# Another order of the steps on three engines: an attention recommender with three layers, values before scores in second-layer steps

### Which function is being tuned?

```python
B, F = x.shape                      # 2048, 24
E, H = 128, 2                       # dh = 64
e = emb_table[x + OFFSETS]
att = e
for l in range(3):
    Q = (att @ Wq[l]).reshape(B, F, H, dh)
    K = (att @ Wk[l]).reshape(B, F, H, dh)
    V = (att @ Wv[l]).reshape(B, F, H, dh)
    scores = jnp.einsum('bfhd,bghd->bhfg', Q, K)
    probs = jax.nn.softmax(scores, axis=-1)
    out = jnp.einsum('bhfg,bghd->bfhd', probs, V).reshape(B, F, E)
    att = out + att
att_out = att.reshape(B, F * E) @ final_w
d = e.reshape(B, F * E)
h = jax.nn.relu(d @ W1 + b1)
h = jax.nn.relu(h @ W2 + b2)
dnn_out = jax.nn.sigmoid(h @ W3 + b3)
return jax.nn.sigmoid(att_out + dnn_out)
```

### What was edited?

In second-layer steps TensorE's order becomes: product with the probabilities, first half of the values, scores, keys of head 0, keys of head 1, second half of the values (before: scores, keys 0, values, keys 1, values). ScalarE copies the first half of the values and makes the exponentials ahead of both key copies. VectorE does the residual addition and the next low part ahead of the row maxima. In last-layer steps the residual product goes ahead of the scores and its copy ahead of the next high part. The waits of a product's operands move one step up inside the loop, and a filler that shifts the program's instructions is shortened from 186 to 177 (44 matmuls of one column and one increment, where there were 46 and two).

```diff
--- before.py
+++ after.py
@@ -81,7 +81,7 @@
 
 
     HALVES = (0, 1)
-    PAGE_FILL = 186
+    PAGE_FILL = 177
 
     x_rows = x.rearrange("b f -> (b f)").rearrange("(c n p) -> n c p", c=NG // P, p=P)
     w1_v = W1.rearrange("(f e) h -> e f h", f=F)
@@ -365,11 +365,15 @@
 
         @block.tensor
         def _(pe):
-            def out_ready(i, k):
-
+            def operands_ready(i, k):
                 lay, p = at(k)
                 pe.wait_ge(blocks_done[lay], count(i, k, BLOCK_DMAS))
                 pe.wait_ge(values_copied[lay], count(i, k))
+
+            def out_ready(i, k):
+
+                if isinstance(i, int) or k % L != 1:
+                    operands_ready(i, k)
 
                 earlier = full_before(i, k)
                 if earlier and (isinstance(i, int) or k % L != 1):
@@ -410,7 +414,6 @@
                 pe.wait_ge(keys_copied[lay], count(i, k))
 
 
-
                 earlier = before(i, k)
                 if earlier and isinstance(i, int):
                     pe.wait_ge(centred_done[at(earlier[1])[0]], count(*earlier))
@@ -429,7 +432,7 @@
                 done = full_before(*back(i, k, 2))
                 pe.wait_ge(att_done[at(done[1])[0]], count(*done))
 
-            def mark_products(i, k):
+            def residual_products(i, k):
 
                 lay, p = at(k)
                 by_quad = inputs[lay][:, p, :, 0:F].rearrange("p (j q) f -> p q j f", q=QB)
@@ -437,6 +440,11 @@
                     last = nc.tensor.matmul(residual_ps[q * Q:(q + 1) * Q, :], mark_w[:, H, :],
                                             by_quad[:, q, :, :], start=True, stop=True)
                 last.then_inc(residual_done, 1)
+
+            def mark_products(i, k):
+
+                lay, p = at(k)
+                by_quad = inputs[lay][:, p, :, 0:F].rearrange("p (j q) f -> p q j f", q=QB)
                 earlier = full_before(i, k)
                 pe.wait_ge(values_copied[at(earlier[1])[0]], count(*earlier))
                 for h in range(H):
@@ -470,15 +478,20 @@
                 lay, p = at(k)
                 if part:
                     pe.wait_ge(values_half[lay], count(i, k))
-                elif k == NP - 1:
-                    pe.wait_ge(dnn_copied, times(i, 2, 2))
-                elif k % L == 1:
+                else:
+
+                    if isinstance(i, int) and lay:
+                        pe.wait_ge(att_done[lay - 1], count(i, k))
+                    elif isinstance(i, int):
+                        pe.wait_ge(e_copied, times(i, 2, p + 1))
+
                     i0, k0 = back(i, k, 1)
-                    if there(i0, k0):
+                    earlier = full_before(i, k)
+                    if k == NP - 1:
+                        pe.wait_ge(dnn_copied, times(i, 2, 2))
+                    elif k % L == 1 and there(i0, k0):
                         pe.wait_ge(marks_copied, count(i0, k0))
-                else:
-                    earlier = full_before(i, k)
-                    if earlier:
+                    elif earlier:
                         pe.wait_ge(values_copied[at(earlier[1])[0]], count(*earlier))
                 for jt in range(part * TV, (part + 1) * TV):
                     last = nc.tensor.matmul(
@@ -505,13 +518,17 @@
                 i3, k3 = back(i, k, L)
 
 
+
                 late = isinstance(i, int) and i == 0
                 if k % L and there(i3, k3) and not late:
                     out_ready(i3, k3)
-                if k % L == 1 and there(i3, k3):
+                if k % L == 1 and there(i3, k3) and not late:
                     out_product(i3, k3)
+                if k % L == 1 and there(i, k) and not late:
+                    values_product(i, k, 0)
                 if lay == LASTL and there(i, k):
                     residual_ready(i, k)
+                    residual_products(i, k)
                 if there(i1, k1):
                     scores(i1, k1)
                 if lay == LASTL and there(i, k):
@@ -522,16 +539,20 @@
                     dnn_product(i)
                 if k % L == 2 and there(i3, k3) and not late:
                     out_product(i3, k3)
+                i2, k2 = next_step(*back(i, k, L))
+                if k % L == 0 and not isinstance(i, int):
+
+                    operands_ready(i2, k2)
                 if there(i, k):
                     pe.wait_ge(low_done[lay], count(i, k))
                     keys_product(i, k, 0)
-                    if lay != LASTL and not late:
+                    if k % L == 2 and not late:
                         values_product(i, k, 0)
                     keys_product(i, k, 1)
                     if late and there(i3, k3):
                         out_ready(i3, k3)
                         out_product(i3, k3)
-                    if late:
+                    if late and lay != LASTL:
                         values_product(i, k, 0)
                     if lay != LASTL:
                         values_product(i, k, 1)
@@ -705,12 +726,13 @@
                 lay, p = at(k)
                 i1, k1 = back(i, k, 1)
                 i2, k2 = next_step(i, k)
+                late = isinstance(i, int) and i == 0
                 if there(i1, k1) and at(k1)[0] != LASTL:
                     copy_values(i1, k1, 1)
+                if lay == LASTL and there(i, k):
+                    copy_residual(i, k)
                 if there(i2, k2):
                     high_part(i2, k2)
-                if lay == LASTL and there(i, k):
-                    copy_residual(i, k)
                 if k == NP - 1 and there(i, k):
                     act.wait_ge(dnn_done, times(i, 1, 1))
                     nc.scalar.copy(h1_part[:, bass.ds(times(i, GS, 0), GS)], dnn_ps).then_inc(dnn_copied, 2)
@@ -718,21 +740,22 @@
                     i0, k0 = back(i, k, 1)
                     for s in turns(i0, k0):
                         copy_fields(i0, s)
-
-                if k % L == 1 and there(i, k):
-                    copy_keys(i, k, 0)
+                if k % L == 1 and there(i, k) and not late:
+                    copy_values(i, k, 0)
                 if there(i1, k1):
                     exponentials(i1, k1)
                 if lay == LASTL and there(i, k):
                     copy_marks(i, k)
                 for n, s in enumerate(turns(i, k)):
                     copy_rows(i, s, n)
-                if k % L != 1 and there(i, k):
+                if there(i, k):
                     copy_keys(i, k, 0)
+                if k % L == 2 and there(i, k) and not late:
+                    copy_values(i, k, 0)
                 if there(i, k):
-                    if lay != LASTL:
-                        copy_values(i, k, 0)
                     copy_keys(i, k, 1)
+                if late and lay != LASTL and there(i, k):
+                    copy_values(i, k, 0)
 
             for lay in range(L):
                 act.wait_ge(w_turned, lay + 1)
@@ -850,16 +873,21 @@
                 i1, k1 = back(i, k, 1)
                 i2, k2 = next_step(i, k)
                 i3, k3 = back(i, k, L)
+
+                if k % L == 1 and there(i3, k3):
+                    add_out(i3, k3)
+                if k % L == 1 and there(i2, k2):
+                    low_part(i2, k2)
                 if there(i1, k1):
                     centre(i1, k1)
-                if at(k3)[0] != LASTL and there(i3, k3):
+                if k % L == 2 and there(i3, k3):
                     add_out(i3, k3)
                 if there(i1, k1):
                     if at(k1)[0] == LASTL:
                         add_marks(i1, k1)
                     else:
                         norm(i1, k1)
-                if there(i2, k2):
+                if k % L != 1 and there(i2, k2):
                     low_part(i2, k2)
 
             dve.wait_ge(x_loaded, 16)
```

### What did one profiled run look like?

One profiled execution on the slowest core, in us unless ns is written; L12 is line 12 of the kernel. 1 busy time (PEld: TensorE's weight loads), 2 busy tenths in 40 slices (PEclk: granted clock), 3 DMA queues, 4 the chain that ended last, 5 costly groups with the idle time before them and its releaser, 6 DMA issues.

```text
span 1205.4 us, 64885 instructions
## 1 busy us (share of the span) xinstructions
PE 1155.0 (96%) x28475; PEld 1058.2 (88%) x28475; DVE 901.3 (75%) x1693; ACT 888.5 (74%) x1459; POOL 389.9 (32%) x424
## 2 busy tenths in 40 slices
PE   5689999999999999999999999999999999999986
PEld 5688899999999999999999999999999999999974
DVE  2368778778877777887877788787778778778864
ACT  2567777777787777778778777877877777787743
POOL 6422333432332343243234324323333432341000
PEclk9899999999999999999999999999999999999987
DMA  3111211221121121112112111211211221121110
GB/s 81 50 49 51 63 46 48 59 55 45 52 61 42 50 61 51 49 52 59 44 50 61 48 51 53 59 42 51 61 46 51 56 57 44 52 60 40 32 24 10
DMA packets 42687, 60.67 MB, mean 50 GB/s; under 512 B 18432, under 2 KB 20120, under 8 KB 42652
## 3 DMA queue, kind: packets, MB, share of 16 engines
q1 hardware_dynamic: 30364, 34.96, 11.4%
q0 software_dynamic: 12288, 25.19, 7.9%
HBM read 26.53 MB, written 0.01 MB: 22 GB/s over the span
## 4 chain that ended last, share of the span: by engine, by line
PE 95%; DVE 2%; issue 1%; ACT 1%; DMA 0%; SPq 0%; ACTq 0%
PE keys_ps L464 36%; PE values_ps L484 20%; PE scores_ps L419 15%; PE out_ps L395 12%; PE out_ps L499 4%; PE values_ps L444 3%; PE values_ps L456 2%; PE out_ps L437 2%; DMA b_sb<-in_L_rec_b_dram 0%; DVE low L810 0%; PE keys_ps L551 0%; DVE centred L785 0%; DVE row_max L780 0%; DVE probsT L829 0%; DVE probs L822 0%
## 5 line engine op out<-in xcount | busy, mean ns | idle before, releaser
L351 POOL DMA_INDIRECT rows<-in_L_rec_emb_table_dram,ids_now x384 | 368.8, 960 | 655.7 <-PE out_ps L499 556.6
L675 ACT COPY keys<-keys_ps 128x768 f32<-128x768 f32 x384 | 307.6, 801 | 134.1 <-PE keys_ps L464 133.9
L484 PE MATMUL values_ps<-wv_sb,input 128*128 128x128 f32 x2048 | 277.7, 279 | 1.5 <-ACT values L647 1.4
L484 PEld LDWEIGHTS values_ps<-wv_sb,input 128*128 128x128 f32 x2048 | 262.1, 192 | 12.6 <-ACT values L647 12.5
L464 PE MATMUL keys_ps<-high,mT_high 128*128 128x384 f32 x768 | 230.7, 382 | 13.4 <-DVE low L810 13.4
L780 DVE TENSOR_REDUCE row_max<-scores_ps 128x16 f32<-128x384 f32 x192 | 106.6, 555 | 182.8 <-PE scores_ps L419 182.8
L464 PE MATMUL keys_ps<-high,mT_low 128*128 128x384 f32 x768 | 200.0, 342 | 0.0
L464 PE MATMUL keys_ps<-low,mT_high 128*128 128x384 f32 x768 | 199.6, 342 | 0.0
L419 PE MATMUL scores_ps<-keys,input 128*32 128x48 f32 x12288 | 187.0, 208 | 6.6 <-ACT keys L675 0.6
L419 PEld LDWEIGHTS scores_ps<-keys,input 128*32 128x32 f32 x12288 | 158.0, 109 | 33.8 <-issue 18.9
L810 DVE TENSOR_TENSOR low<-input,high 128x768 fp32r<-128x768 f32 x192 | 178.5, 930 | 3.4 <-ACT high L638 3.4
(11 more groups left out here) (90 smaller groups left out, 900.3 us busy)
## 6 DMA issues: line engine op xcount, KB each, us to landing
blocks<-probsT SPq DMA_DIRECT2D x512, 64.0 KB
rows<-in_L_rec_emb_table_dram,ids_now POOLq DMA_INDIRECT x384
w_sb<-in_L_rec_W_dram SPq DMA_DIRECT2D x1, 384.0 KB
x_int<-in_r_x_dram SPq DMA_DIRECT2D x1, 192.0 KB, 2.7
wq_sb<-in_L_rec_Wq_dram SPq DMA_DIRECT2D x1, 192.0 KB
wk_sb<-in_L_rec_Wk_dram SPq DMA_DIRECT2D x1, 192.0 KB
wv_sb<-in_L_rec_Wv_dram SPq DMA_DIRECT2D x1, 192.0 KB
cst<-consts_dram SPq DMA_DIRECT2D x1, 145.5 KB, 2.5
```

The source lines that it names most:

```text
L351: nc.gpsimd.indirect_dma_start(out=rows[:, s * GPS + k, :], out_offset=None, in_=emb_table, in_offset=bass.IndirectOffsetOnAxis(ap=ids_now ...
L484: last = nc.tensor.matmul(values_ps[:, (jt % TV) * E:(jt % TV + 1) * E], inputs[lay][:, p, jt * QB:(jt + 1) * QB, :].rearrange("p b f -> p ...
L675: copied = nc.scalar.copy(keys[:, h, :, :].rearrange("p b f -> p (b f)").rearrange("p (c n) -> p c n", c=2), keys_ps[:, h, :, 0:HALF])
```

### How long did it take before?

| what | before |
|---|---|
| runs | 1207.22, 1211.66, 1211.89 us |
| profiled execution, its time / its span | 1207.24 us / 1205.4 us |
| PE (TensorE matmul) busy | 1155.0 us, 96% |
| PEld (weight load, overlaps PE) busy | 1058.2 us, 88% |
| VectorE (DVE) busy | 901.3 us, 75% |
| ScalarE (ACT) busy | 888.5 us, 74% |
| PE in the chain of waits that ends last | 95% |
| PE busy in the stretch 600 to 1100 us | 497.00 of 500 us |
| granted TensorE clock there | 1.00 |

### Did it help?

Run time went up by 3.1%.

The changed kernel takes 1247.76 us (median of four runs, 1246.35 to 1249.21) where the kernel before took 1210.2 us beside it: ratio 1.0313, 95% interval 1.0285 to 1.0341. It is slower by 37.6 us. The profiled execution has a span of 1245.0 us.

What follows compares the result with a forecast made beforehand. The prediction took TensorE to set the time in the steady loop, busy 497 of 500 us. Its terms summed as 1211.7 - 19 + 13 - 2 = 1203.7 us, forecast as 1204, between 1191 and 1221.

Steps and rivals of the forecast that it cites:

- the change acts on two: Steady loop: of TensorE's short holes between products, the change touches two, in last-layer steps and in second-layer steps.
- Last-layer steps, 0.3 us each, 19 us in all: Residual product ahead of the scores fills TensorE's wait for the key copy: 0.3 us in each of 64 steps, 19 less.
- Second-layer steps, 0.15 to 0.25 us each, 13 us lost in all: Later scores delay exponentials and key copies on ScalarE, so next scores wait: 0.15 to 0.25 us, 64 times, 13 more.
- The way to the other side: Second-layer chain of maxima, exponentials, key copies ends 0.6 us later: 38 us lost against 21 gained, about 1229; slower 0.21.
- The first and last turns, 2 us: Where keys wait for low parts in those turns, an earlier low part on VectorE may give back 2 us.

### Why was the prediction wrong?

The prediction was 1204 us, in a range of 1191 to 1221, and faster the likeliest; the kernel takes 1247.76 us, 37.6 us more than before.

**The main cause.** The change also moves TensorE's wait for the blocks of probabilities up, inside the loop, from the product that reads them to ahead of the preceding last-layer step's keys, some 2.3 us earlier. The four transfers that bring the blocks are issued one after another by one engine and land 3.9 us after the probabilities are turned (613.81 to 617.72 us in the changed kernel's chain of waits). With both waits put back and all else as changed, the last of the four landed near 610.13 us: 1.6 us ahead of the product that reads them (611.75), but 0.64 us after the start of the keys (609.49). So at the product the wait is free, and at the keys it is not; there it closes a circle from keys to landing to keys, which then sets the period. With both waits put back the kernel took 1194.2 us: the early wait costs 53.6 us, 0.92 us in each of the 58 last-layer steps of the loop. With only the values' wait early it took 1193.3 us, so it is the transfer. With both waits one product of keys later than in the change it took 1199.3 us. The early wait alone, added to the kernel before, made 1276.6 us out of 1208.3.

**The step that failed.** The prediction said that "the change acts on two" holes of TensorE, one in last-layer and one in second-layer steps, and summed only these. The moved wait, which the description of the change names, had no term. The sentence ahead of it, that "only short holes between its products can close or open", was true, but the new hole was a third one. It could have been priced from the trace before:

```profile
631.54 0.71 DVE L829 STREAM_TRANSPOSE probsT<-probs 128x512 f32<-128x512 f32 x1
...
634.83 0.60 PE L464 MATMUL keys_ps<-high,mT_high 128*128 128x384 f32 x2
...
637.10 1.15 PE L395 MATMUL out_ps<-blocks,values 64*64 64x48 f32 x64
```

The turned probabilities were done at 632.25 us, the keys of the last-layer step began at 634.83 and the product at 637.10; with the landing at 3.9 us behind the first, near 636.2 (an estimate, with the 3.9 us taken from the changed kernel), the wait is free at the product and about 1.3 us long at the keys.

The Trainium skill, "DMA: Bandwidth & Descriptors", section "Rules for kernel authors", says to issue a transfer early, compute, and wait on its semaphore late. The runs agree, with 1194.2 us for the late wait and 1247.8 us for the early one. The same page of the Trainium skill, in "Anatomy of one DMA — SWDGE (gpsimd) path", gives a fixed cost of about 2.0 us for a transfer issued by GpSimd; here the last of the four, issued by SyncE, landed 2.00 us after it was issued.

**Last-layer steps, 0.3 us each, 19 us in all.** The prediction had the scores wait for the key copy, and the residual product, put ahead of them, fill that wait with its whole 0.3 us. The direction was right, the size double what it is: with the residual product ahead of the scores as the only change the kernel took 1198.4 us, 9.9 us less. The hole was not 0.3 us wide. Before, the scores started 1.14 us after the values ahead of them (631.27 to 632.41), and such a half of the values takes up 1.09 us with scores behind it even where no copy holds these; so the key copy accounts for some 0.05 us. The residual product can start 0.99 us after the values (613.56 to 614.55 in the changed kernel) and the scores after it, 1.34 us behind the values. So 0.2 us of the 0.3 are given back at once, and the rows' transposes come 0.15 us earlier against those values (2.78 instead of 2.93 us); in 64 steps that is 9.6 of the 9.9 us.

**Second-layer steps, 0.15 to 0.25 us each, 13 us lost in all.** The prediction let the scores of such a step start later by one half of the values, and the exponentials and both key copies hold the next scores. Its centred scores "about 641.4" should be 641.6 by its own numbers (638.18, 0.8 and 2.6), and the 0.8 us for the half of the values is 1.09 with the scores behind it. Alone, without the early wait and the residual's move, the new order took 1226.2 us, 17.9 us more, and the scores waited for the key copies as forecast; the term was somewhat low. But its effect is no constant that adds up. Alone the two reorderings give +17.9 and -9.9 us; together, with the waits back, they give -14.1 us instead of +8. In the table the next scores wait for the key copies in the order alone and hardly when the residual goes first as well. The second difference is in the 64 scores products, which take 1.05 to 1.11 us to the next keys in the order alone and 0.83 to 0.99 with both; the maxima that wait for their end shift with that. Where they take longer, one hole of 0.1 to 0.25 us stands inside the group, and in every turn near the same product: behind the 33rd to 37th in the kernel before, behind the 46th or 47th in one half of a turn and the 58th to 60th in the other in the order alone, and none in most turns of the changed kernel. A fixed place in the program would fit a cost of where the instructions lie better than one of an operand; that is not shown. Every edit shifts them, and the change also shortens the filler that does so (186 to 177); as no run changes the filler alone, its part in the +17.9 and in the -14.1 us is not known. For the early wait it is no rival: added with the filler left at 186 that wait cost 68 us, and the waits are named in the trace.

Distances between starts on TensorE in us, medians over most of the half turns between 400 and 900 us, worked out from each timeline; the two numbers are the two halves of a turn, the first the one with the small dense network:

| kernel | rows' transposes to keys | scores to keys, second layer | last values to scores, second layer | half turns | time |
|---|---|---|---|---|---|
| before | 0.63 / 0.63 | 1.04 / 1.22 | 1.09 / 1.09 | 17.96 / 17.31 | 1208.3 |
| changed | 1.41 / 1.52 | 0.82 / 0.84 | 1.25 / 1.34 | 18.56 / 18.10 | 1247.8 |
| changed, both waits back | 0.63 / 0.63 | 0.83 / 0.99 | 1.10 / 1.07 | 17.66 / 17.11 | 1194.2 |
| before, early wait added | 1.83 / 1.35 | 1.05 / 1.36 | 1.09 / 1.09 | 19.20 / 18.27 | 1276.6 |
| before, residual first alone | 0.63 / 0.63 | 1.30 / 0.92 | 1.09 / 1.09 | 18.06 / 16.80 | 1198.4 |
| before, second-layer order alone | 0.63 / 0.63 | 1.11 / 1.05 | 1.35 / 1.51 | 18.32 / 17.75 | 1226.2 |

On average over these turns the changed kernel's turn is 36.67 us and that with the waits back 34.95; 1.72 us in 29 turns are 50 of the 53.6 us.

**The way to the other side.** The prediction's counter-case, 1229 us, put the danger in ScalarE's chain of exponentials and key copies. That chain is real (the order alone 17.9 us slower), but it is not what made the changed kernel slow: there the scores waited 12.5 us for key copies in all. The chance of 0.21 for a slower kernel rested on it, and not on the cause found.

**The first and last turns, 2 us.** The prediction hoped that an earlier low part would shorten the waits of the keys there. These waits took 14.2 us after and 13.4 before: no gain.

### What carries over to other kernels?

On an engine that goes through a fixed list, a wait moved up is a dependency of everything behind it: list each moved wait as a term of its own, and compare the time at which its producer lands with the start of the work that now stands behind it. Here the blocks landed 1.6 us before their product; a wait moved up by about half of the 2.3 us cost 5 to 6 us in all, and by all of it 54, as the whole circle from the keys to the landing had become the period. Two reorderings that feed the same chain are to be timed together, since their single effects did not add here, and a filler that shifts the instructions is a change of its own, to be timed alone.

### What did the runs show of the hardware?

The same eight products with the values take up 0.81 us of TensorE (the distance to the next start) when keys follow, which use the same 128*128 form, and 1.09 us when the scores with their 128*32 form follow, even where no copy holds these (changed kernel, first half of the values at 603.10, scores at 604.19, key copy ended at 602.93). The Trainium skill, "TensorEngine Tiling (Array Packing)", section "Key Properties", says that switching the tiling mode drains the engine; the 0.28 us agree with it, though they are no fixed price: with the residual product behind, also of the 128*32 form, the same eight took up 0.99 us (613.56 to 614.55). Moving values ahead of scores thus adds a boundary of that kind.

The 64 scores products of one second-layer step took between 0.82 and 1.36 us to the next keys in kernels where their operands and shapes are the same. No wait is shown for it. The longer ones have one or two holes of 0.1 to 0.25 us inside the group, each at nearly the same product in every turn, at another product in each kernel, and none in most turns of the changed kernel. That fits a cost of where the instructions lie in the program; as no run moves the instructions and nothing else, the cause stays open.
